# ScalarE also fetches single rows by byte address for one edge tile in six rounds

**Trace summary.** The page is one execution under the profiler, slowest core; times in us unless marked ns, Lnnn a source line. Parts: engine busy times, 40 slices in busy tenths (PEclk is TensorE's granted clock), DMA queues, the critical chain, the costliest instruction groups (busy, mean ns, idle before and its releaser), DMA issues.

```text
span 1986.8 us, 29842 instructions
## 1 busy us (share of the span) xinstructions
PE 1364.6 (69%) x6657; PEld 1040.2 (52%) x6657; DVE 1232.5 (62%) x4648; ACT 593.9 (30%) x1489; POOL 1486.7 (75%) x1579
## 2 busy tenths in 40 slices
PE   1756676766676777676666676676777677767676
PEld 1755555555455555555545555555555555555554
DVE  7788475656565656565656565656566665565566
ACT  2423423232323232323232223322223323232322
POOL 7777777777777777777777777777777777777774
PEclk9887878888888888887888788878888888788888
DMA  5222222222222222222222222222222222222221
GB/s 126 58 59 61 57 58 60 61 61 60 60 61 61 60 60 61 61 60 61 61 61 60 61 61 61 60 61 61 61 60 61 61 61 60 61 61 61 60 60 42
DMA packets 94490, 122.28 MB, mean 62 GB/s; under 512 B 39730, under 2 KB 68781, under 8 KB 94316
## 3 DMA queue, kind: packets, MB, share of 16 engines
q0 software_dynamic: 50144, 102.80, 20.5%
q1 hardware_dynamic: 43974, 17.56, 3.6%
q10 hardware_dynamic: 198, 0.00, 0.0%
HBM read 113.76 MB, written 6.40 MB: 60 GB/s over the span
## 4 chain that ended last, share of the span: by engine, by line
POOL 65%; issue 22%; DVE 8%; PE 3%; ACT 1%; DMA 1%; DVEq 0%; SPq 0%; ACTq 0%; POOLq 0%
POOL rows L741 33%; POOL rows_other L741 32%; PE agg L1731 1%; DVE work L1389 1%; DVE codes L1386 1%; DVE onehot L1216 1%; PE msg L1758 0%; DMA work<-in_src_dram 0%; DVE root_a L1290 0%; DVE messages_T L1232 0%; ACT sums_room L809 0%; PE turn L1813 0%; ACT work L809 0%; DVEq L1223 0%; ACT agg L809 0%
## 5 line engine op out<-in xcount | busy, mean ns | idle before, releaser
L741 POOL DMA_INDIRECT rows<-in_x_dram,src_T x857 | 813.5, 949 | 262.1 <-issue 260.6
L741 POOL DMA_INDIRECT rows_other<-in_x_dram,src_T x675 | 637.5, 944 | 205.8 <-issue 205.8
L1731 PE MATMUL agg<-onehot,rows 128*128 128x128 f32 x1714 | 293.0, 334 | 264.4 <-DMA rows<-in_x_dram,src_T 262.7
L1758 PE MATMUL msg<-sums_room,w_type 128*128 128x320 f32 (+1 forms) x1552 | 438.9, 438 | 17.2 <-issue 13.9
L1265 DVE SCALAR_TENSOR_TENSOR sums_room<-turn,x_turned 128x128 f32<-128x128 f32 x696 | 145.5, 280 | 437.7 <-PE turn L1777 437.7
L1731 PEld LDWEIGHTS agg<-onehot,rows 128*128 128x128 f32 x1714 | 264.5, 240 | 284.4 <-issue 283.3
L1731 PE MATMUL agg<-onehot,rows_other 128*128 128x128 f32 x1350 | 223.4, 325 | 243.5 <-DMA rows_other<-in_x_dram,src_T 242.9
L1758 PEld LDWEIGHTS msg<-sums_room,w_type 128*128 128x128 f32 x1552 | 301.2, 202 | 127.1 <-issue 33.3
L1731 PEld LDWEIGHTS agg<-onehot,rows_other 128*128 128x128 f32 x1350 | 200.7, 230 | 259.0 <-issue 258.8
L809 ACT ACTIVATE sums_room<-agg 128x512 f32<-128x512 f32 x293 | 173.3, 591 | 365.9 <-PE agg L1731 363.4
L1216 DVE TENSOR_TENSOR onehot<-code_T,codes 128x640 f32<-128x640 f32 (+1 forms) x294 | 244.3, 859 | 16.5 <-PE agg L1731 16.5
(11 more groups left out here) (217 smaller groups left out, 1323.3 us busy)
## 6 DMA issues: line engine op xcount, KB each, us to landing
w_hh_rows<-in_x_dram SPq DMA_DIRECT2D x1664, 0.5 KB
rows<-in_x_dram,src_T POOLq DMA_INDIRECT x857, 2.5
rows_other<-in_x_dram,src_T POOLq DMA_INDIRECT x675
x_ring<-in_x_dram SPq DMA_DIRECT2D x340, 16.0 KB
out_dram<-out_tile SPq DMA_DIRECT2D x340, 16.0 KB
x_ring<-in_x_dram SPq DMA_DIRECT2D x12, 64.0 KB
out_dram<-out_tile SPq DMA_DIRECT2D x12, 64.0 KB
work<-in_dst_dram SPq DMA_DIRECT2D x1, 609.4 KB
```

Source lines behind the costliest of these rows:

```text
L741: nc.gpsimd.indirect_dma_start(out=to, out_offset=None, in_=x[:, :], in_offset=bass.IndirectOffsetOnAxis(ap=index, axis=0),).then_inc(done ...
L1731: last = nc.tensor.matmul(agg[c][:, ds(offs[c][k] * TYPES, CODES)], tile_rows, onehot[c][:, k, :], start=False, stop=True, skip_group_chec ...
L1758: nc.tensor.matmul(msg[:, 0:cols], w_type[:, t, :], sums[:, t, 0:cols], start=t == 0, stop=False, skip_group_check=True)
```

**Old kernel.**

| | before |
|---|---|
| time, median of 3 runs | 1989.29 us (1987.21 to 1990.23) |
| profiled execution: time / span of its core | 1988.57 / 1986.8 us |
| GpSimd busy | 1486.7 us (75%) |
| TensorE busy, granted clock | 1364.6 us (69%), 0.847 |
| DVE busy | 1232.5 us (62%) |
| ScalarE busy | 593.9 us (30%) |
| DMA packets, bytes, mean rate | 94490, 122.28 MB, 62 GB/s |

**Reference program.**

```python
all_msgs = jnp.einsum('nh,thd->ntd', h, message_W) + message_b   # 8 edge types
msg = all_msgs[src, edge_type]
messages = jax.ops.segment_sum(msg, dst, num_segments=num_nodes)
gi = messages @ gru_w_ih.T + gru_b_ih
gh = h @ gru_w_hh.T + gru_b_hh
r = sigmoid(i_r + h_r); z = sigmoid(i_z + h_z)
n = tanh(i_n + r * h_n)
return layernorm(x + ((1.0 - z) * n + z * h))
```

**Change tried.** ScalarE does for one more tile in six rounds what SyncE does: rounds 17, 23, ..., 95, which are 14 tiles of 128 rows. Their gathers are left out on GpSimd. The rows go into two rooms in turn (a spare slot of `rows` and a third of `w_hh_rows`). Portions follow the activations of the n gate (weight 5) and the copies of the second group (weight 3) of each round; by the shares of the code that is 12 or 16 rows, and 8, in most rounds. One more ScalarE activation makes the byte addresses, SyncE copies 14 rows of addresses to one partition, and the gather into the spare slot for the last round waits for round 95. `fetched_tiles` takes the tile out of the gathers and of the count that TensorE waits for.

```diff
+    FETCH_STEPS, SYNC_STEPS = (6,), (6,)
+    FETCH_FIRST, SYNC_FIRST = EARLY + 6, EARLY + 9
+    FETCH_SHARE, SYNC_SHARE = (5, 3), (1, 2)
+    FETCH_PLACES, SYNC_PLACES = (15, 11, 7), (7, 15, 11)
...
+        fetch_src = w_ih_rows[:, 0, :].bitcast(I32)
+        fetch_index = bias_part[0][0:1, :].bitcast(I32).rearrange("o (s e) -> o s e", e=P)
...
+        fetch_rooms = [rows[:, SPARE_SLOT, :], w_hh_rows[:, 2, :]]
...
-            places = (sync_place(r),) * sync_fetches(r)
+            places = (fetch_place(r),) * fetches(r) + (sync_place(r),) * sync_fetches(r)
...
@@ sync
+                    if fetches(r - 1):
+                        m = FETCH_ROUNDS.index(r - 1) + 2
+                        if m < len(FETCH_ROUNDS):
+                            sp.wait_ge(tiles_done[2], r)
+                            load_fetch_index(m)
...
@@ gpsimd
-                pool.wait_ge(tiles_done[2], EARLY)
+                pool.wait_ge(tiles_done[2], FETCH_ROUNDS[-1] + 1)
                 gather(rows[:, SPARE_SLOT, :], src_T[:, SPARE_COL:SPARE_COL + 1], gathered_last[SPARE_SLOT])
...
@@ scalar
+            def fetch_rows(r, behind):
+                if (r, behind) not in FETCH_SHARES:
+                    return
+                m, begin, end = FETCH_SHARES[r, behind]
+                if begin == 0:
+                    act.wait_ge(fetch_index_in[m % 2], (m // 2 + 1) * 16)
+                    if m > 1:
+                        act.wait_ge(tiles_done[2], FETCH_ROUNDS[m - 2] + 1)
+                for a in range(begin, end, LOADED):
+                    _, numbers = nc.values_load_multi_w_load_instructions(
+                        fetch_index[0:1, m % 2, a:min(a + LOADED, end)], engines=[act.engine], min_val=0, ...)
+                    for p, first in enumerate(numbers, a):
+                        act.dma_start(fetch_rooms[m % 2][p:p + 1, :].bitcast(U8),
+                                      x_bytes[ds(first, ROW_BYTES)].rearrange("(o n) -> o n", o=1)).then_inc(fetched[m % 2], 16)
...
                 finish_n(r - LAG - 1)
+                fetch_rows(r, 0)
                 for c in range(3):
                     act.wait_ge(tiles_done[c], r + 1)
...
                     if c == 1:
                         copy_loops(r)
+                        fetch_rows(r, 1)
...
@@ tensor
-                    if k in apart:
+                    if k in apart and start + k == fetch_place(r):
+                        m = FETCH_ROUNDS.index(r)
+                        tile_rows = fetch_rooms[m % 2]
+                        pe.wait_ge(fetched[m % 2], (m // 2 + 1) * P * 16)
```

More of the change, by code:

```diff
@@ L70, in gnn_kernel @@
     ROW_BYTES = 4 * P
-    SYNC_STEPS, SYNC_FIRST, SYNC_SHARE = (6,), EARLY + 9, (1, 2)
-    SYNC_PLACES = (7, 15, 11)
-    SYNC_SLOT = SYNC_PLACES[0] % ROW_TILES
+    FETCH_STEPS, SYNC_STEPS = (6,), (6,)
+    FETCH_FIRST, SYNC_FIRST = EARLY + 6, EARLY + 9
+    FETCH_SHARE, SYNC_SHARE = (5, 3), (1, 2)
+    FETCH_PLACES, SYNC_PLACES = (15, 11, 7), (7, 15, 11)
+    FETCH_SLOT, SYNC_SLOT = FETCH_PLACES[0] % ROW_TILES, SYNC_PLACES[0] % ROW_TILES
     def target_rounds(first, steps):
@@ L79, in target_rounds, with fetch_place @@
         return tuple(rounds)
+    FETCH_ROUNDS = target_rounds(FETCH_FIRST, FETCH_STEPS)
     SYNC_ROUNDS = target_rounds(SYNC_FIRST, SYNC_STEPS)
+    def fetch_place(r):
+        return FETCH_PLACES[(r - EARLY) % 3]
     def sync_place(r):
@@ L101, in share_rows @@
         return shares
+    FETCH_SHARES = share_rows(FETCH_ROUNDS, FETCH_SHARE)
     SYNC_SHARES = share_rows(SYNC_ROUNDS, SYNC_SHARE)
     LOADED = 16
-    assert all((ROUND * o + place) % ROW_TILES == SYNC_SLOT for o, place in enumerate(SYNC_PLACES))
+    assert all((ROUND * o + place) % ROW_TILES == slot for places, slot in ((FETCH_PLACES, FETCH_SLOT), (SYNC_PLACES, SYNC_SLOT))
+               for o, place in enumerate(places))
     REACH = (P + SPAN + SAMPLE) // SAMPLE
@@ L353, in gnn_kernel @@
         fields_copied = sem("fields_copied")
-        sync_src_ready = sem("sync_src_ready")
+        fetch_src_ready = sem("fetch_src_ready")
+        fetch_index_in = [sem(f"fetch_index_in{s}") for s in range(2)]
+        fetched = [sem(f"fetched{s}") for s in range(2)]
         sync_index_in = [sem(f"sync_index_in{s}") for s in range(2)]
@@ L452, in sync_fetches, with fetches @@
             return isinstance(r, int) and r in SYNC_ROUNDS
+        def fetches(r):
+            return isinstance(r, int) and r in FETCH_ROUNDS
         def fetched_tiles(r, c):
-            places = (sync_place(r),) * sync_fetches(r)
+            places = (fetch_place(r),) * fetches(r) + (sync_place(r),) * sync_fetches(r)
             return [place - START[c] for place in places if START[c] <= place < START[c] + GROUPS[c]]
@@ L631, in sync_rows, with load_fetch_index @@
                                      x_bytes[ds(first, ROW_BYTES)].rearrange("(o n) -> o n", o=1)).then_inc(sync_fetched[m % 2], 16)
+            def load_fetch_index(m):
+                row = row_of(FETCH_ROUNDS[m], fetch_place(FETCH_ROUNDS[m]))
+                sp.dma_start(fetch_index[0:1, m % 2, :], fetch_src[row:row + 1, :]).then_inc(fetch_index_in[m % 2], 16)
             def round_(r):
@@ L657, in _ @@
                     round_(r)
-                sp.wait_ge(sync_src_ready, 1)
+                sp.wait_ge(fetch_src_ready, 2)
                 sp.wait_ge(bias_in, PARTS * 16)
                 for m in range(2):
+                    load_fetch_index(m)
                     load_sync_index(m)
@@ L933, in fields_as_floats @@
                         act.wait_ge(fields_ready, 1)
-                        nc.scalar.activation(sync_src[0:ROWS, :], src_words[:, SYNC_SLOT * P:(SYNC_SLOT + 1) * P], ACT.Copy,
-                                             scale=float(ROW_BYTES)).then_inc(sync_src_ready, 1)
+                        for to, slot in ((fetch_src, FETCH_SLOT), (sync_src, SYNC_SLOT)):
+                            nc.scalar.activation(to[0:ROWS, :], src_words[:, slot * P:(slot + 1) * P], ACT.Copy,
+                                                 scale=float(ROW_BYTES)).then_inc(fetch_src_ready, 1)
             def copy_field(n):
@@ L965, in round_ @@
                         copy_messages(r - LAG, (added, r))
+            def fetch_rows(r, behind):
[8 more added lines that the diff above has]
+                    _, numbers = nc.values_load_multi_w_load_instructions(
+                        fetch_index[0:1, m % 2, a:min(a + LOADED, end)], engines=[act.engine], min_val=0,
+                        max_val=(NODES - 1) * ROW_BYTES,
+                        skip_runtime_bounds_check_because="first bytes of rows, whose numbers the gathers take")
+                    for p, first in enumerate(numbers, a):
+                        act.dma_start(fetch_rooms[m % 2][p:p + 1, :].bitcast(U8),
+                                      x_bytes[ds(first, ROW_BYTES)].rearrange("(o n) -> o n", o=1)).then_inc(fetched[m % 2], 16)
             def packed_round(r):
@@ L1726, in sum_tiles @@
                     tile_rows = place[:, start + k, :]
-                    if k in apart:
+                    if k in apart and start + k == fetch_place(r):
+                        m = FETCH_ROUNDS.index(r)
+                        tile_rows = fetch_rooms[m % 2]
+                        pe.wait_ge(fetched[m % 2], (m // 2 + 1) * P * 16)
+                    elif k in apart:
                         m = SYNC_ROUNDS.index(r)
```

**Forecast.** GpSimd's gathers were taken to set the pace of the packed rounds: 1989.3 less 14 x 1.249 = 17.5 gives 1971.8 us, plus 0.7 us for preparation and late portions, 1972.5 us; range 1969 to 1982, faster 0.89.

**After the run.** New time over old: 0.9916, so faster.

| | before | after |
|---|---|---|
| time, median of 8 runs each, taken in the same rounds | 1989.56 us (1987.21 to 1990.79) | 1972.66 us (1971.86 to 1974.21) |
| ratio, 95% interval | | 0.9916 [0.9905, 0.9927] |
| profiled execution: time / span | 1988.57 / 1986.8 us | 1974.57 / 1972.8 us |
| GpSimd busy | 1486.7 us | 1473.3 us |
| ScalarE busy | 593.9 us | 593.9 us |

The kernel is 16.9 us faster. ScalarE's busy time does not move, because loading a register and issuing a DMA are not counted as busy; the 1792 new DMAs show only in the packets, in the list of issues and in the timeline.

What follows compares the result with a forecast made beforehand.

Steps and rivals of the forecast that it cites:

- The main cause: GpSimd, packed rounds: 14 gathers fewer at 1.249 us each, 17.5 us, all on the path.
- the 0.7 us allowed above the sum: Allowance for the extra preparation and the occasional late portion, taking the sum of 1971.8 us to 1972.5 us.
- Both portions fit: ScalarE: first portion 4.2 to 5.6 us in a 7.17 us gap, second 2.6 us in 5.01; TensorE's copies not later.
- The gathers keep their pace beside small DMAs: GpSimd: gathers keep their pace while SyncE issues such rows, which speaks against the 1792 added DMAs slowing them.
- strongest way to slower: GpSimd: 20 ns more issue on about 1300 gathers, 26 us, time about 1998 us; slower overall given 0.05.
- GpSimd works up to two rounds ahead and doesn't feel an overrun: Packed rounds: even a portion overrunning by a microsecond or two is not felt by GpSimd.
- The mild miss: ScalarE's issue dearer, 0.6 us a row: first portion 9.6 us, 2.4 us over its gap; no chance of its own given.
- The tail: After the last gather: the tail stays, with no gain or loss counted.

**Why the prediction was right, and where it was not.**

**The main cause is shown.** GpSimd's gathers set the pace of the packed rounds, one every 1.249 us with nothing but 0.3 us of its own issue between them; the change takes away 14, which gives 14 x 1.249 = 17.5 us, and 16.9 us were measured (ratio 0.9916, interval 0.9905 to 0.9927, so plus or minus 2.2 us). That the median of 1972.66 us lies 0.2 us from the forecast of 1972.5 is in part luck: single runs spread from 1971.86 to 1974.21, and the 0.7 us allowed above the sum had no row behind it. With the 14 gathers left out and no rows fetched at all the kernel took 1974.07 us, and with the rows fetched and the gathers put back 1990.67 us: the gain belongs to the gathers, and the 1792 row DMAs cost nothing that can be measured.

**"Both portions fit" held, with one price read wrongly.** It was predicted that 12 or 16 rows take ScalarE 4.2 to 5.6 us in a gap of 7.17 us, and 8 rows 2.6 us in one of 5.01. The changed kernel shows 5.21 us for 16 and 2.65 us for 8. But SyncE's 2.57 and 5.57 us did not hold the register loads, although the prediction said so: a load is an instruction of its own, on SyncE before the change with 721 ns for 8 numbers and 1165 ns for 16, on ScalarE with 724 ns for 8, 957 to 962 for 12 and 1192 for 16. It begins while the activation before it still runs, so the first portion kept ScalarE from 1018.0 to 1024.2 us, 6.2 us, and `x_turned` began at 1025.1. The second gap was also read from one round: it was 5.01 us there and 3.67 us in the next. The Trainium skill, page "DMA: Bandwidth & Descriptors", section "Latency and other measured facts", puts the floor of such a load at about 600 ns; the shortest here was 557 ns, for 8 numbers, and the median of all 952 ns.

**"The gathers keep their pace beside small DMAs" held.** The prediction's strongest way to slower was 20 ns more for each gather's issue. The mean gather into `rows_other` went from 944 to 945 ns. By the same page of the Trainium skill, section "Issuing engines are not separate DMA queues", issuing from several engines only saves the time of the issuing sequencer, "which is usually small relative to the DMA itself". The first half agrees with the trace: DMA share 0.24 and 61 GB/s in both kernels. The second does not carry over here: a gather landed 2.5 us after its issue in the median, and 1.249 us of GpSimd per gather, half of that, is the whole of the bottleneck.

**"GpSimd works up to two rounds ahead and doesn't feel an overrun" was wrong as it stood.** It was right for the change and stated without its condition. ScalarE and TensorE form a circle of one turn per round: ScalarE copies sums, counts and x; the second portion; the copy of the third sums; TensorE's weights, or ScalarE's gate activations and first portion if these take longer; and again `x_turned`. VectorE's norm and masks run beside the weights. Rounds ahead absorb part of one late turn, not a late turn every round. With all rows put behind the second group's copies the turns took 21.3 us in the mean (21.5 in the one looked at, against 20.0 for 16 gathers), and the kernel took 2107.48 us, 135 us more than the changed one with the same work. With the larger portion put second and the smaller first, so that the second overran its gap some 53 times but the turns stayed at 19.6 us in the mean (18.4 in the one looked at), it took 1972.24 us. So neither the gap nor the rounds ahead is the limit but the turn beside the gathers.

**A late copy also cost TensorE its clock, on the circle.** With all rows in the second gap TensorE stood idle for 418.8 us before the matmuls of the weights, which waited for nothing in the changed kernel, and these took 545.4 us in place of 405.0. Taken out of the 84 turns these 140 us would bring the mean from 21.3 to 19.6 us, the pace of the gathers (an estimate from these numbers). By that estimate the longer portions alone would about have stayed within the gathers' pace, and it was the slower work behind TensorE's wait that took the turns over it. No run held the clock and moved the rows, so this share is read from the trace and not tested.

**The mild miss was priced with the wrong measure.** At 0.6 us a row, it was said, the first portion would overrun its gap by 2.4 us and "eat part of the gain". No run made an issue dearer. The nearest gave ScalarE a tile in every three rounds: its portions with their loads took 9.7 to 11.1 us and 6.0 us, a turn 22.4 to 23.9 us, nearly all of it ScalarE's own program, and the kernel took 2247.05 us, 13% more than before, although it had 13 gathers fewer than the changed kernel. Beside its portions ScalarE spent 6.7 us of the turn of 22.4. With that rest, 0.6 us a row with the load included gives 18.7 us for a turn with 12 and 8 rows and 21.1 for one with 16 and 8, in the mean of six 19.5 us, just under the 19.6 us of the gathers. With the first portion's load of 0.8 to 1.0 us on top the mean is about 20.4, and 84 turns lose some 65 us. Both are estimates; they say that the loss at this price lies between nothing and several times the gain, and that the gap does not tell which.

**The tail.** The profiled execution gained only 14.0 us of span (1986.8 to 1972.8), though GpSimd ended 16.2 us earlier (last gather started at 1965.60, now at 1949.41). The last application of the weights explains most of it. Chain of waits, before and then after:

```profile
1965.72 3.69 PE msg L1876 x16
```

```profile
1950.11 5.38 PE msg L1928 x16
```

In those stretches the granted clock was 1.00 before and 0.68 after. With the larger portion put second the same 16 matmuls took 3.69 us and the span was 1970.7 us, and with the 14 gathers left out and no rows fetched they took 5.32 us; so it goes with the execution and not with the row DMAs.

**What to carry to other kernels.**

Where one engine's fixed price per instruction is the pace, take instructions from it and give them to an engine that waits: the gain is the count times the spacing of the pace-setter, read from its timeline. Before pricing the work on the helper, find the shortest serial circle that it stands in and add the new work to that; what counts is one turn of the circle beside the pace-setter's round, and what the mean turn has beyond it is paid in every round. Ask too which engine of the circle will now wait, and whether its work behind the wait gets slower. Busy time (ScalarE: 30%) says nothing of this room: it leaves out issue and register loads, and the room was 18.75 to 20 us a round against a turn that one misplaced portion brought to 21.5 us.

**What the runs showed that was not expected.**

- A register load for 16 addresses on ScalarE took 1.19 us and one for 8 took 0.72 us, as much as four and two row DMAs (213 ns each and 29 ns for a move, 0.32 to 0.33 us a row in a portion). In the kernel with all rows in the second gap the loads are 6% of the chain that ended last and the rows 23%.
- Delay on ScalarE lengthened TensorE's work too. In one round of that kernel TensorE had waited 3.82 us for the copy, and its 16 matmuls for the weights took 7.25 us where a round of the kernel before has 4.47. Timeline, then granted clock by stretch (third column from the right), of that kernel:

```profile
1003.35 7.25 PE L1810 MATMUL msg<-sums_room,w_type 128*128 128x320 f32 x16 [3.82 <-ACT agg L836]
```

```profile
1002.00:1006.00 4.00, 2.65 (x5) 1.85 (x6) 1.79 (x7) 2.04 (x6) 2.94 (x4) 0.50 0.20 50
1006.00:1009.00 3.00, 3.00 (x7) 1.87 (x6) 2.55 (x14) 0.00 (x0) 2.23 (x3) 0.54 0.15 44
1009.00:1011.00 2.00, 2.00 (x11) 1.53 (x11) 2.00 (x10) 0.00 (x0) 0.60 (x1) 1.00 0.26 66
```

  The clock was 0.50 (1.2 GHz) while they began and 1.00 (2.4 GHz) after, so the wait was paid partly twice. It was so in most rounds: the weights took over 6 us in 49 of the 60 rounds that the timeline shows whole between 300 and 2100 us, and in none before the change. The mean clock of the whole span hides it, 0.838 against 0.844 in the changed kernel, because the matmuls of the gathered rows, which wait less there, became faster (293 and 280 ns in the mean, in the changed kernel 332 and 327).
